# The multipliers of the diagonal units: copied by ACT, or carried by transfers that SP issues

## What was changed

The step "mix" leaves ACT's order. SP gets it instead: for each d unit four transfers from `V` to `P`, 64 partitions by 512 numbers each (128 KB), with the same waits (the slots of `V` are there, the slot of `P` is free). In SP's order they stand ahead of the first cut of weights whose wait is for a unit beyond `mix_at(n)`. `cut_at` holds the cuts' waits, which stay as they were. The d unit's multiplication on DVE waits for all four transfers, on one of two semaphores in turn.

```diff
+def cut_at(c, cut):
+    if c < W_SLOTS:
+        return 0
+    first = W_LAST[c - W_SLOTS] + 1
+    return min(first + W_APART * cut, W_FIRST[c] - 8) if cut else first
...
-    steps += [(mix_at(n), ("mix", UNITS[n][0], n)) for n in D_AT]
...
-        mixed = sem("mixed")
+        mixed = [sem(f"mixed{n}") for n in range(2)]
...
+            def mix(n):
+                g, (_, k) = UNITS[n]
+                a, rows = A_INDEX[n], SIZES[g]
+                wait_v(sp, g * PAIRS + PAIRS - 1 - k)
+                wait(sp, red_done, quads_before(a))
+                lo, hi = slice(0, D), slice(D, 2 * D)
+                for to, b, source, at in ((hi, 0, hi, k), (lo, 0, lo, k + 1), (lo, 1, hi, k + 2), (hi, 1, lo, k + 3)):
+                    sp.dma_start(P[to, a % P_SLOTS, b, :rows], V[source, v_slot(g, at), :rows]
+                                 ).then_inc(mixed[D_AT.index(n) % 2], 16)
...
+                while mixes < len(D_AT) and mix_at(D_AT[mixes]) < cut_at(c, 0):
+                    mix(D_AT[mixes])
+                    mixes += 1
                 if c >= W_SLOTS:
-                    sp.wait_ge(main_done, W_LAST[c - W_SLOTS] + 1)
+                    sp.wait_ge(main_done, cut_at(c, 0))
...
+                    while mixes < len(D_AT) and mix_at(D_AT[mixes]) < cut_at(c, cut):
+                        mix(D_AT[mixes])
+                        mixes += 1
                     if c >= W_SLOTS and cut:
-                        sp.wait_ge(main_done, min(W_LAST[c - W_SLOTS] + 1 + W_APART * cut, W_FIRST[c] - 8))
+                        sp.wait_ge(main_done, cut_at(c, cut))
...
+            for n in D_AT[mixes:]:
+                mix(n)
...
-                elif kind == "mix":
-                    k, a = UNITS[x][1][1], A_INDEX[x]
-                    wait_v(act, g * PAIRS + PAIRS - 1 - k)
-                    wait(act, red_done, quads_before(a))
-                    lo, hi = slice(0, D), slice(D, 2 * D)
-                    for to, b, source, at in ((hi, 0, hi, k), (lo, 0, lo, k + 1), (lo, 1, hi, k + 2), (hi, 1, lo, k + 3)):
-                        last = act.copy(P[to, a % P_SLOTS, b, :rows], V[source, v_slot(g, at), :rows])
-                    last.then_inc(mixed, 1)
...
                     if unit[0] == "d":
                         v = p
-                        dve.wait_ge(mixed, D_AT.index(n) + 1)
+                        mix, turn = D_AT.index(n) % 2, D_AT.index(n) // 2
+                        dve.wait_ge(mixed[mix], 16 * 4 * (turn + 1))
```

More of the change, by code:

```diff
@@ L555, in _ @@
             sp.dma_start(idx[:, TILES[0]:, :], ids[:, TILES[0]:, :]).then_inc(idx_rest, 16)
+            mixes = 0
+            def mix(n):
[7 more added lines that the diff above has]
+                                 ).then_inc(mixed[D_AT.index(n) % 2], 16)
             for c, (group, load) in enumerate(CHUNKS):
```

## What the kernel has to compute

```python
e = jnp.stack([tbl_0[ids[:, 0]], ..., tbl_39[ids[:, 39]]], axis=1)      # 2048 x 40 x 64
vi = e[:, i_idx, :]                                                    # 780 pairs i < j
vj = e[:, j_idx, :]
viW = jnp.einsum('bpd,pde->bpe', vi, W)                                # W: 780 x 64 x 64
z = jnp.einsum('bpe,bpe->bp', viW, vj)
h = jnp.concatenate([z, dense_ctx], axis=1)
h = jnp.maximum(h @ W_top1 + b_top1, 0.0)
h = jnp.maximum(h @ W_top2 + b_top2, 0.0)
y = h @ W_top3
```

## The kernel as it stood

| | us |
|---|---|
| median of 3 runs | 1160.86 |
| lowest and highest run | 1159.98, 1162.97 |
| span of the profiled execution, first to last instruction | 1158.4 |
| PE busy | 1128.4 |
| DVE busy | 980.5 |
| ACT busy | 915.8 |
| POOL busy | 694.9 |

### One profiled run, no edit

One profiled execution on the slowest core, in us unless ns is written; L12 is line 12 of the kernel. 1 busy time (PEld: TensorE's weight loads), 2 busy tenths in 40 slices (PEclk: granted clock), 3 DMA queues, 4 the chain that ended last, 5 costly groups with the idle time before them and its releaser, 6 DMA issues.

```text
span 1158.4 us, 46094 instructions
## 1 busy us (share of the span) xinstructions
PE 1128.4 (97%) x17504; PEld 411.4 (36%) x17504; DVE 980.5 (85%) x899; ACT 915.8 (79%) x6965; POOL 694.9 (60%) x834
## 2 busy tenths in 40 slices
PE   6999998999999999999999999999999999999999
PEld 2323333333333333333333333333333333333333
DVE  8699999999866789999975779999986678999970
ACT  1598899889575879999766688999956688999961
POOL 7765565555667667777667656766666666641200
PEclk9999999999999999999999999999999999999999
DMA  6323232232313123232322223323231322322200
GB/s 175 107 71 91 63 90 72 56 89 69 82 46 86 49 67 90 69 89 72 92 51 72 55 59 82 76 65 91 69 87 42 83 48 66 90 57 73 58 14 0
DMA packets 70667, 82.92 MB, mean 72 GB/s; under 512 B 15728, under 2 KB 59520, under 8 KB 70316
## 3 DMA queue, kind: packets, MB, share of 16 engines
q1 hardware_dynamic: 50960, 60.01, 17.8%
q0 software_dynamic: 19456, 19.96, 9.1%
q10 hardware_dynamic: 32, 0.01, 0.0%
HBM read 79.91 MB, written 0.01 MB: 69 GB/s over the span
## 4 chain that ended last, share of the span: by engine, by line
PE 78%; ACT 9%; DVE 7%; issue 5%; DMA 1%; SPq 0%; DVEq 0%
PE Ups L872 31%; PE Zps L892 16%; PE Ups L865 15%; PE Ups L914 9%; ACT PB L653 7%; DVE P L788 4%; PE Ups L851 3%; PE Ups L836 3%; PE Ups L921 2%; DVE PB L777 2%; ACT P L674 1%; DMA V<-tbl 1%; DVE zB L746 1%; ACT V L661 0%; PE Ups L902 0%
## 5 line engine op out<-in xcount | busy, mean ns | idle before, releaser
L653 ACT ACTIVATE PB<-PB 128x64 f32<-128x64 f32 x3408 | 815.3, 242 | 71.8 <-DVE PB L777 68.6
L788 DVE TENSOR_TENSOR P<-Ups,V 128x1024 f32<-128x1024 f32 x504 | 599.0, 1216 | 94.8 <-PE Ups L872 92.4
L633 POOL DMA_INDIRECT stage<-tbl,idx x512 | 485.5, 948 | 278.7 <-PE Ups L872 96.5
L653 ACT ACTIVATION_READ_ACCUMULATOR PB<-PB 128x1 f32 x3408 | 641.4, 188 | 0.0
L872 PE MATMUL Ups<-V,wf 64*32 64x512 f32 x8384 | 535.4, 591 | 10.6 <-ACT V L661 4.6
L777 DVE TENSOR_TENSOR PB<-Ups,VN 128x1024 f32<-128x1024 f32 x256 | 311.8, 1218 | 23.6 <-PE Ups L865 21.2
L892 PE MATMUL Zps<-P,sel 64*32 64x512 f32 x4192 | 282.4, 590 | 0.0
L865 PE MATMUL Ups<-wf,V 64*32 64x512 f32 x4096 | 275.6, 590 | 3.6 <-ACT V L661 2.2
L872 PEld LDWEIGHTS Ups<-V,wf 64*32 64x32 f32 x8384 | 152.3, 106 | 290.3 <-issue 165.5
L608 POOL TENSOR_TENSOR PB<-PB 128x512 f32<-128x512 f32 (+4 forms) x160 | 97.6, 610 | 69.4 <-DVE PB L777 58.6
L892 PEld LDWEIGHTS Zps<-P,sel 64*32 64x32 f32 x4192 | 80.9, 107 | 138.6 <-issue 134.4
(11 more groups left out here) (37 smaller groups left out, 196.5 us busy)
## 6 DMA issues: line engine op xcount, KB each, us to landing
wf<-w_units SPq DMA_DIRECT2D x336, 160.0 KB
stage<-tbl,idx POOLq DMA_INDIRECT x512
V<-tbl SPq DMA_DIRECT2D x8, 250.0 KB
w1s<-w SPq DMA_DIRECT2D x1, 1792.0 KB, 8.9
VN<-tbl,idx POOLq DMA_INDIRECT x96, 2.6
w2s<-w SPq DMA_DIRECT2D x1, 512.0 KB, 8.6
idx<-ids SPq DMA_DIRECT2D x1, 240.0 KB, 15.1
z<-dense_t SPq DMA_DIRECT2D x4, 32.0 KB, 3.0
```

The costliest lines, as they stand in the source:

```text
L633: pool.indirect_dma_start(out=natural_rows(m, t)[:, D * f:D * f + D], out_offset=None, in_=tables[field][:, :], in_offset=bass.IndirectOff ...
L653: last = act.activation(p, p, ACT.Copy, accum_out=zB[:, t, at:at + 1])
L788: dve.tensor_tensor(p, Ups[:, slot, :, :rows], v, ALU.mult).then_inc(mul_done, 1)
```

## On the chip

Run time went down by 0.59%.

The changed kernel took 1154.69 us, median of 4 runs (1154.36 to 1155.05), beside 1161.91 for the kernel before (4 runs, 1159.98 to 1163.59): a ratio of 0.9941, 95% interval 0.9929 to 0.9953. The forecast was 1154.6 in 1151.5 to 1160.0. The span of the profiled execution went from 1158.4 to 1152.3 us. Of the four runs of the kernel before, two took 1159.98 and 1160.86 us and two 1162.97 and 1163.59; against the lower two, the change gives 5.7 us.

A forecast was written before the change was run, and what follows sets the result against it. PE, busy 1128.4 of 1158.4 us, was taken as the bound, with ACT's copies paying only where idle time hangs on them. Six terms summed to 6.3 us: 1160.86 - 6.3 = 1154.6, range 1151.5 to 1160.0.

The forecast's parts named there:

- The places: Only the chain's five copy sets (63, 112, 189, 475, 943 us) and one at 751 pay; gain 5.7 to 8.8 us.
- The terms: Gains: 0.71 us at 63, 1.5 at 112, 2.4 at 189, 0.74 at 475, 0.3 at 751, 0.69 at 943.
- The term for 112 us: Ramp, PE waiting for a copy into V: gain 1.5 us, taken between PE's 1.84 and DVE's 1.17 idle.
- The bound by DVE's idle time: At 112 us, DVE's wait of 1.17 us behind PE, used as the least gain there.
- The landing: SP's four transfers per set: 4.9 us from the preceding weight cut's issue, 0.8 us under the shortest lead.
- nothing charged: At DVE's d units: sets land within their leads, so no cost was subtracted for late transfers.
- The rule against half-height transfers: For the sets' transfers: two on disjoint partition halves serialize on the same 16 engines; sum would stay 6.3 us.
- estimate of 3.2 us for the set: Landing of a set's 512 KB in line, from 2.0 us fixed plus bytes / 436e3 on GpSimd's path.
- Slower: Late landings at DVE's d units, no cushion: net +4.2 us at 7.0 us per set, +24 at 8.6; chance 0.08.
- The stall only moves: In the ramp DVE takes the time back; 2.9 us of gain stays, 1158 us; chance 0.10.
- Partly late: Sets take 6.2 to 6.5 us; nine leads lose 2.7 to 5.4 us together, 1157.3 to 1160; chance 0.20.
- gathers late: Sets delay gathers, so PE's transposes wait: 6 us lost and nothing gained, 1160.6; chance 0.02.

The follow-up runs named there:

- six on SP: Changed kernel, but only the sets at 63, 112, 189, 475, 751 and 943 us go by transfer, ACT copying the other fourteen: 1154.62 us, ratio 0.9946.
- fourteen others on SP: Changed kernel, but with those six sets copied by ACT and only the remaining fourteen carried by transfers: 1161.35 us, ratio 1.0008 to the kernel before.
- n-2: Changed kernel with the sets' place in SP's order at n - 2 in place of n - 4: 1171.1 us, ratio 1.0075 to the kernel before.
- n: Changed kernel with the sets' place in SP's order at n in place of n - 4: 1213.69 us, ratio 1.0456 to the kernel before.
- where ACT issues: Kernel before, with ACT's four copies of each set replaced by four transfers that ACT issues at the same place: 1162.49 us, ratio 1.0011.

## Afterwards

### Why the prediction was right, point by point

- **The places.** Right: the chain's five sets and the one at 751 us give all of the gain (six on SP), the rest none (fourteen others on SP).
- **The terms.** By the shifts above: 0.94 at 63 us (0.71 forecast), 2.29 at 189 (2.4), 0.79 at 475 (0.74), 0.32 at 751 (0.3), 0.81 at 943 (0.69). The term for 112 us was mis-sized: 1.5 forecast. PE gained 2.08 there and gave back 0.46 at unit 62, waiting for DVE, and 0.37 at unit 73, waiting for a copy into V; with 0.29 lost at unit 53 already the place is worth about 1.0. The bound by DVE's idle time, 1.17, was the nearer one. The prediction took the stretch behind it for one in which PE and DVE wait for each other. It is ACT's: from the product of DVE at 117.83 (120.26 before) ACT runs sums and copies into V without a break up to PE's wait at 139.28, as it did before. That product came 2.43 us earlier, 0.95 more than the 1.48 gained until then, and no more than that can be kept. The dense layers of group 2 cost 0.25 more. Sum 5.9, forecast 6.3. ACT waiting for that product, and the chain behind it:

```profile
119.06 0.26 ACT L685 ACTIVATE PB<-PB 128x64 f32<-128x64 f32 x1 [3.23 <-DVE PB L801]
```

```profile
117.83 1.21 DVE PB L801
119.04 0.02 issue
119.06 7.28 ACT PB L685 x60
126.34 0.47 ACT V L693
126.81 11.95 ACT PB L685 x100
138.76 0.48 ACT V L693
```

- **What is not the change's.** The first 0.54 us stand at the first step, before any d unit. The comparison of spans has it in, and the 0.35 us lost behind PE's last step too; the sum of 5.9 has neither.
- **The median moved more than the span,** 7.2 against 6.1 us, since the change also removes the upper bunch; the prediction has no term for the granted clock. It met 1154.69 partly by luck: the median that it started from, 1160.86, was a run of the lower bunch, like the profiled execution (granted clock 1.000), and the later one of before, 1161.91, lies between the bunches. Within the sum, 0.23 too little at 63 us and 0.5 too much at 112 offset each other in part.
- **The landing.** Forecast 4.9 us from the issue of the cut ahead, measured 0.4 + 4.8 = 5.2. The parts were off in opposite ways: issues 0.60 us and not 0.40, the last transfer landing 2.9 us after its issue and not 3.3. The leads covered it at eighteen units. DVE waited 0.55 and 0.26 us at two of the nine with leads of 5.7 to 6.0, where a set took longer than the median: at 289.36 us the last transfer landed 4.5 us after its issue, at 871.24 one issue took 1.48 us. So the "nothing charged" was 0.8 us of waiting, and the cover as thin as the prediction said.
- **The rule against half-height transfers.** The time of a set hangs on the number of transfers: 4.8 us with four, 3.9 with two of the same bytes. That agrees with the advice of the Trainium skill, "DMA: Bandwidth & Descriptors", "Rules for kernel authors", to use one transfer of 128 partitions in place of two on halves of them. The reason that it gives, that the halves share the same engines, is not what the difference shows: the bytes are the same, and what went is issues. The prediction's estimate of 3.2 us for the set was 1.6 too low; it has no term for the three further issues, 1.8 us.
- **The rivals.** "Slower" was priced right in kind: hardly a cushion behind a late set (n-2, n), though without the clock that falls behind long waits. "The stall only moves" happened at one place, for 0.8 of 2.1 us. "Partly late" and "gathers late" did not happen; without any multipliers the kernel is at most 1 us faster.

### What to carry to other kernels

An engine that is 79% busy can owe time in a few places only: take from the chain the pieces of the line to be moved, from the timeline the idle time that hangs on each, and cap each by the idle time of the engine that follows. In this kernel a transfer in place of a copy was nearly free as long as the lead was longer than issues plus landing, and dear at once beyond it: 5.2 us needed as a rule, up to 6.3, 5.7 there at the least, and two units less cost some 16 us. The engine that issued it without loss was the one without work. When the times of a kernel fall into bunches, look at the granted clock of each run before comparing medians.

### What the runs showed that was not expected

- The granted clock fell to 0.50 for 3.41 us after PE had stood idle: 2.80 us ahead of 204.36 in the fourteen-others kernel; in the kernel with place n there were seven such stretches ahead of its last layers, six of 3.41 us and one of 6.83, all at d units where PE had been idle for 2.9 to 4.0 us. It did so behind shorter idle times in other places: 1.3 to 2.2 us ahead of three stretches in the kernel with place n-2, 1.98 us ahead of one where ACT issues. It was not each time: the profiled execution of the kernel before had 2.82 us of idle time and kept 1.00, and so did the kernel with place n behind idle times of 2.48 and 3.29 us (ahead of 316.51 and 411.86). In the fourteen-others kernel the stretch cost 1.5 us, by the shift of the two PE steps in it; the two bunches of the kernel before lie about 2.3 us apart, and the rest is not explained. That the clock was lower in the upper runs is measured run by run. That it falls at the wait near 203 us in the kernel before is inferred, from the fourteen-others profile and from the missing upper bunch when that wait is short: no profiled execution of the kernel before was an upper one. Why it falls behind one wait and not behind another is open.
- What an issue takes on SP depends on the kind of transfer and on what was issued just before it. By the medians of the changed kernel's trace: a cut of weights alone 0.33 us, right behind another cut 0.43, right behind a set 0.59; a transfer of multipliers alone or behind a cut 0.47, right behind another of its kind 0.60.
- ACT's sequencer issues transfers while its datapath works off what it was given: four issues left it idle for 1.12 us at the set of 112 us, though they span 2.4 us. At the set of 471 us, with one issue of 1.84 us, they left it idle for 2.37.
